# Middle pass of a four-layer convolution block: blur by half-size matmuls at the corners, two transposes moved from TensorE to DMA, and a new order of the slot

## The diff under test

The blur works on both halves of the output together (`blur_pair`): for f, two full matmuls, one for each half from its own half of the input, and then two of 64 rows by 64 columns, which bring what each half gets from the four image rows of the other that touch it; they lie in opposite corners of the array. Then the same for q. The mask above the threshold (`over`) and the normalised third image (as its fp16 high and low part) are turned by DMA transposes, where TensorE turned them before. The high and low part of the third image are now made before the turn, in SBUF. Its normalisation comes in two halves and writes its output in another order (w before k). The convolution of tile t-2 stands behind the second and the third pair of the blur, where it stood behind the first and the third. VectorE's statistics of its output come one slot later. The exponential writes over the variance, and the order of the work in ScalarE's and VectorE's slots is new (ScalarE's is left out below). The core of the diff:

```diff
-        x3hat = sb("p2_x3hat", [P, FEAT])
+        x3hat = sb("p2_x3hat", [P, W, CH])
...
-        weight = sb("p2_weight", [P, 4, UNIT])
...
+        over_rows = sb("p2_over_rows", [P, C, 2, P], F16)
+        x3_hi, x3_lo = sb("p2_x3_hi", [P, W, CH], F16), sb("p2_x3_lo", [P, W, CH], F16)
...
+        def part_of(rows, g):
+            return rows[:, :, CH // GROUPS * g:CH // GROUPS * g + CH // GROUPS]
...
+                    for o in range(2):
+                        sp.dma_start_transpose(out=over_rows[:, :, o, :], in_=flat(over[:, o])).then_inc(over_in, 16)
...
+                    for out, rows in ((x3T_hi, x3_hi), (x3T_lo, x3_lo)):
+                        sp.dma_start_transpose(out=out[:], in_=rows[:].rearrange("p w k -> p (w k)")).then_inc(x3T_in, 16)
...
+            def blur_pair(t, it, cg):
+                u = 4 * it + 2 * cg
+                top, low = slice(0, P // 2), slice(P // 2, P)
+                m = [flat(part(mask, t.place(2), cg, h)) for h in range(2)]
+                s = [flat(part(sq, it, cg, h)) for h in range(2)]
                 pe.wait_ge(mask_done if it else mask_in, t.times(4, 2 * cg + 2))
+                for o in range(2):
+                    need(pe, fsq_done, t.times(8, u + o - 1))
+                    need(pe, diff_done, t.times(8, u + o - 1))
+                    nc.tensor.matmul(f_ps[o][:], blur[:, o, P * o:P * o + P], m[o], start=True, stop=False, skip_group_check=True)
+                nc.tensor.matmul(f_ps[0][low], blur[top, 1, P // 2:P], m[1][top], start=False, stop=True,
+                                 tile_position=(0, P // 2), skip_group_check=True).then_inc(f_done, 1)
+                nc.tensor.matmul(f_ps[1][top], blur[low, 0, P:P + P // 2], m[0][low], start=False, stop=True,
+                                 tile_position=(P // 2, 0), skip_group_check=True).then_inc(f_done, 1)
                 pe.wait_ge(sq_done[it], t.times(2, cg + 1))
+                for o in range(2):
+                    need(pe, var_done, t.times(8, u + o - 1))
+                    nc.tensor.matmul(q_ps[o][:], blur[:, o, P * o:P * o + P], s[o], start=True, stop=False, skip_group_check=True)
+                nc.tensor.matmul(q_ps[0][low], blur[top, 1, P // 2:P], s[1][top], start=False, stop=True,
+                                 tile_position=(0, P // 2), skip_group_check=True).then_inc(q_done, 1)
+                nc.tensor.matmul(q_ps[1][top], blur[low, 0, P:P + P // 2], s[0][low], start=False, stop=True,
+                                 tile_position=(P // 2, 0), skip_group_check=True).then_inc(q_done, 1)
...
+                if exists(t + 3, tiles):
+                    pe.wait_ge(mask_in, t.times(4, n + 13))
+                elif exists(t - 1, tiles):
+                    pe.wait_ge(y3_done, t.times(4, n - 3))
+                if n == 0:
+                    pe.wait_ge(x3T_in, t.times(32, 32))
...
+                cur, nxt, old = (exists(t + k, tiles) for k in (0, 1, -2))
+                if cur:
+                    blur_pair(t, 0, 0)
+                if nxt:
                     pe.wait_ge(xhat_done, t.times(1, 2))
                     for j in range(4):
+                        if exists(t - 3, tiles):
+                            pe.wait_ge(y3_done, t.times(4, j - 11))
                         else:
                             need(pe, mask_in, t.times(4, j + 1))
                         for k in range(CG):
+                            c = CG * (j // 2) + k
+                            last = nc.tensor.transpose(ps[j][:, P * k:P * k + P], xhat[:, HW * c + P * (j % 2):HW * c + P * (j % 2) + P], ident)
                         last.then_inc(tr_mask, 1)
                 if cur:
+                    blur_pair(t, 0, 1)
                 if old:
+                    conv(t - 2, 0)
+                    conv(t - 2, 1)
+                if cur:
+                    blur_pair(t, 1, 0)
+                if old:
+                    conv(t - 2, 2)
+                    conv(t - 2, 3)
+                if cur:
+                    blur_pair(t, 1, 1)
...
-                act.activation(weight[:, u % 4, :], var[:, u % 4, :], ACT.Exp, scale=-10.0).then_inc(weight_done, 1)
+                act.activation(var[:, u % 4, :], var[:, u % 4, :], ACT.Exp, scale=-10.0).then_inc(weight_done, 1)
...
+            def normalise_x3(t, half):
+                need(act, x3_lo_done, t.times(4))
+                act.wait_ge(rooted[1], t.times(1, 1))
+                for g in (2 * half, 2 * half + 1):
+                    act.activation(part_of(x3hat, g), group(x3[:], g).rearrange("p (k w) -> p w k", w=W), ACT.Identity,
+                                   bias=shift[1][:, g:g + 1], scale=rstd[1][:, g:g + 1]).then_inc(x3hat_done, 1)
+            def high_x3(t):
+                need(act, x3T_in, t.times(32))
+                need(act, x3_lo_done, t.times(4))
+                for g in range(GROUPS):
+                    act.wait_ge(x3hat_done, t.times(4, g + 1))
+                    act.activation(part_of(x3_hi, g), part_of(x3hat, g), ACT.Copy).then_inc(x3_hi_done, 1)
...
+                dve.scalar_tensor_tensor(step[:, u, :], var[:, u % 4, :], 1.0, step[:, u, :], ALU.min, ALU.mult).then_inc(step_done, 1)
+            def x3_low(t, g):
+                dve.wait_ge(x3_hi_done, t.times(4, g + 1))
+                need(dve, x3T_in, t.times(32))
+                dve.tensor_tensor(part_of(x3_lo, g), part_of(x3hat, g), part_of(x3_hi, g), ALU.subtract).then_inc(x3_lo_done, 1)
...
+                cur, nxt, prv, far, old = (exists(t + k, tiles) for k in (0, 1, -1, 2, -3))
                 f = t + 2
                 if cur:
+                    weighted(t, 0, 0, 0)
                     differences(t, 0, 0, 1)
                     weighted(t, 0, 0, 1)
                 if old:
+                    dve.wait_ge(y3_done, t.times(4, -8))
+                    need(dve, st_stored, t.times(16, -48))
                     for c in range(C):
                         dve.bn_stats(y_st[:, c, :], y3[:, :, H * c:H * c + H])
                     dve.drain()
                     for c in range(C):
                         last = dve.bn_aggr(y_mv[:, c, :], y_st[:, c, :])
                     last.then_inc(y3_stats, 1)
+                if nxt:
+                    for j in range(4):
+                        dve.wait_ge(tr_mask, t.times(4, j + 5))
+                        dve.tensor_scalar(flat(part(mask, (t + 1).place(2), j // 2, j % 2)), ps[j][:], 0.0, 1.0,
+                                          ALU.max, ALU.min).then_inc(mask_in, 1)
+                if cur:
+                    differences(t, 0, 1, 0)
+                if prv:
+                    need(dve, x3_stored, t.times(16, -16))
+                    need(dve, x3hat_done, t.times(4, -4))
+                    dve.wait_ge(over_in, t.times(32))
+                    for j in range(2):
+                        at = slice(FEAT // 2 * j, FEAT // 2 * j + FEAT // 2)
+                        dve.tensor_tensor(x3[:, at], over_rows[:].rearrange("p c o b -> p (c o b)")[:, at],
+                                          xs[:, (t - 1).place(4), at], ALU.add).then_inc(x3_done, 1)
+                if cur:
+                    differences(t, 0, 1, 1)
+                    weighted(t, 0, 1, 0)
+                    weighted(t, 0, 1, 1)
+                if prv:
+                    dve.wait_ge(x3_done, t.times(2))
+                    norm_stats(t - 1, 1, x3[:])
+                if far:
+                    dve.wait_ge(x2_done, f.times(1, 1))
+                    norm_stats(f, 0, xs[:, f.place(4)])
+                if cur:
+                    differences(t, 1, 0, 0)
                     differences(t, 1, 0, 1)
                     weighted(t, 1, 0, 0)
                     weighted(t, 1, 0, 1)
                     threshold(t, 0)
+                if cur:
+                    differences(t, 1, 1, 0)
                 if prv:
                     for j in range(4):
                         x3_low(t - 1, j)
                 if cur:
+                    differences(t, 1, 1, 1)
                     weighted(t, 1, 1, 0)
                     weighted(t, 1, 1, 1)
+                    threshold(t, 1)
                 if nxt:
                     differences(t + 1, 0, 0, 0)
```

More of the change, by code:

```diff
@@ L777, in pass_2 @@
         over_done = sem("p2_over")
-        tr_over = sem("p2_tr_over")
+        over_in, turn_clear = sem("p2_over_in"), sem("p2_turn_clear")
         x3_done = sem("p2_x3_done")
         x3hat_done = sem("p2_x3hat_done")
-        tr_x3, x3_hi_done, x3_lo_done = sem("p2_tr_x3"), sem("p2_x3_hi"), sem("p2_x3_lo")
+        x3_hi_done, x3_lo_done = sem("p2_x3_hi"), sem("p2_x3_lo")
+        x3T_in = sem("p2_x3T_in")
         conv_done, y3_done = sem("p2_conv"), sem("p2_y3_done")
@@ L806, in slot @@
                 g = t + 4
+                if exists(t - 1, tiles):
+                    sp.wait_ge(over_done, t.times(2))
+                    sp.sem_inc(turn_clear, 1)
+                    need(sp, x3_done, t.times(2, -2))
```

(130 more changed lines are left out.)

44 lines of the change are left out of this document (10 added, 34 removed).

## What the kernel has to compute

```python
def blur(m):  # 7x7 Gaussian, sigma 1.5, each channel by itself, zero padding 3
    return conv(m, kern, padding=3, groups=C)

def layer2(x):
    mask = clip(x, 0, 1)
    for _ in range(2):
        filtered = blur(mask)
        local_var = maximum(blur(mask * mask) - filtered * filtered, 0)
        edge_weight = exp(-10 * local_var)
        mask = edge_weight * filtered + (1 - edge_weight) * mask
    return (mask > 0.5).astype(x.dtype)

x = x + tt_matvec(gn(x), core0, core1, core2) + tt_bias     # layer 0
x = x + relu(batch_norm(conv3x3(gn(x), L1_lin_w)))          # layer 1
x = x + layer2(gn(x))                                       # layer 2
x = x + relu(batch_norm(conv3x3(gn(x), L3_lin_w)))          # layer 3
    # gn: 4 groups of 2 channels, per image; batch_norm: over all images, with gamma and beta
```

## The kernel as it stood

| | |
|---|---|
| measured time, median of 3 | 6383.02 us |
| profiled execution, its own time | 6383.04 us |
| its span | 6381.2 us |
| TensorE busy over the span | 90% |
| VectorE, ScalarE, GpSimd busy over the span | 55%, 42%, 32% |
| granted clock, mean over the span | 0.953 of full speed |

### Profiler output for the unedited kernel

The page is one execution under the profiler, slowest core; times in us unless marked ns, Lnnn a source line. Parts: engine busy times, 40 slices in busy tenths (PEclk is TensorE's granted clock), DMA queues, the critical chain, the costliest instruction groups (busy, mean ns, idle before and its releaser), DMA issues. The chain is left out here.

```text
span 6381.2 us, 86337 instructions
## 1 busy us (share of the span) xinstructions
PE 5740.4 (90%) x28328; PEld 3036.1 (48%) x28328; DVE 3528.0 (55%) x7485; ACT 2658.0 (42%) x4163; POOL 2030.0 (32%) x2127
## 2 busy tenths in 40 slices
PE   7999999999999999999959999999999999997000
PEld 4454444544454444544435555555555555554000
DVE  5333333333333333333338888888888888886333
ACT  3111111111111111111127777777777777774777
POOL 2343333333333333333323333333333333331000
PEclk9999999999999999999979999999999999998555
DMA  2444444443444434443432333333333333321999
GB/s 55 100 106 119 107 99 103 115 114 100 99 107 119 106 100 103 116 113 100 100 117 96 109 106 108 110 106 106 106 106 106 106 106 106 106 94 78 419 425 404
DMA packets 658451, 813.03 MB, mean 127 GB/s; under 512 B 575480, under 2 KB 575736, under 8 KB 576120
## 3 DMA queue, kind: packets, MB, share of 16 engines
q1 hardware_dynamic: 658176, 809.32, 40.7%
HBM read 338.38 MB, written 336.59 MB: 106 GB/s over the span
## 5 line engine op out<-in xcount | busy, mean ns | idle before, releaser
L557 PE MATMUL p_tt<-tt_hi,p_xT_hi 128*128 128x512 f16 x4096 | 1553.5, 379 | 25.6 <-DMA p_xT_lo<-p_x_lo 19.7
L557 PE MATMUL p_tt<-tt_lo,p_xT_hi 128*128 128x512 f16 x4096 | 1553.4, 379 | 0.0
L557 PE MATMUL p_tt<-tt_hi,p_xT_lo 128*128 128x512 f16 x4096 | 1553.3, 379 | 0.0
L646 DVE SCALAR_TENSOR_TENSOR p_x<-p_tt,p_x 128x512 f32<-128x512 f32 x256 | 177.1, 692 | 1477.5 <-PE p_tt L557 1477.5
L590 ACT ACTIVATE p_x_hi<-p_hat 128x512 f16<-128x512 f32 x256 | 161.6, 631 | 1939.3 <-DVE p_hat L664 1928.1
L890 PE MATMUL p_f<-p_mask,p_blur 128*128 128x512 f32 x2048 | 966.6, 594 | 1.0 <-ACT p_fsq L984 1.0
L896 PE MATMUL p_q<-p_sq,p_blur 128*128 128x512 f32 x2048 | 962.4, 592 | 1.1 <-ACT p_sq L1000 1.1
L852 POOL TENSOR_TENSOR p_mask<-p_mask,p_step 128x512 f32<-128x512 f32 x256 | 327.0, 1278 | 1351.3 <-DVE p_step L1116 1349.5
L557 PEld LDWEIGHTS p_tt<-tt_hi,p_xT_hi 128*128 128x128 f16 x4096 | 401.0, 98 | 508.4 <-DMA p_xT_lo<-p_x_lo 20.0
L557 PEld LDWEIGHTS p_tt<-tt_hi,p_xT_lo 128*128 128x128 f16 x4096 | 401.0, 98 | 483.6 <-issue 1.1
L557 PEld LDWEIGHTS p_tt<-tt_lo,p_xT_hi 128*128 128x128 f16 x4096 | 401.0, 98 | 475.5 <-issue 1.1
(11 more groups left out here) (119 smaller groups left out, 9019.8 us busy)
## 6 DMA issues: line engine op xcount, KB each, us to landing
x_rows<-p_x SPq DMA_DIRECT2D x128, 1024.0 KB, 6.3
y_rows<-p_y SPq DMA_DIRECT2D x128, 1024.0 KB, 4.0
p_y<-y_rows SPq DMA_DIRECT2D x128, 1024.0 KB, 7.2
p_x<-x_rows SPq DMA_DIRECT2D x128, 1024.0 KB, 7.5
p_x<-in_x_dram SPq DMA_DIRECT2D x64, 1024.0 KB, 8.5
out_dram<-p_relu SPq DMA_DIRECT2D x64, 1024.0 KB, 9.1
p_xT_hi<-p_x_hi SPq DMA_TRANSPOSE x256, 2.4
p_xT_lo<-p_x_lo SPq DMA_TRANSPOSE x256, 2.5
```

The lines of the kernel that those rows point to most:

```text
L557: last = nc.tensor.matmul(tt_ps[n % 2][:], a[:, k, :], group(b[:, k, :], n), start=(k == 0 and i == 0), stop=(k == BLOCKS - 1 and i == 2))
L646: dve.scalar_tensor_tensor(group(x1[:], g).rearrange("p (n k) -> p n k", k=W), tt_ps[g % 2][:].rearrange("p (k n) -> p n k", k=W), 1.0 / T ...
```

## Forecast, written ahead of the run

TensorE was taken to bound the middle pass at 39.4 us a tile; its work falls to 34.2, 2.5 idle makes about 36.7, 2.7 less, 173 us over 64 tiles: 6210 us, between 6090 and 6320 in 8 cases of 10.

## Timing with the edit

New time over old: 1.0775, so slower.

The change makes the kernel slower: 6878.63 us (median of four runs, 6872.16 to 6884.4) against 6383.48 us of the kernel before, a ratio of 1.0775 (95% interval 1.0756 to 1.0793).

The account below looks back on a forecast made before the run.

Parts of the forecast that it names:

- The work taken from TensorE: Middle pass: turning `over` and the third image goes from TensorE to DMA, saving about 2.8 us a tile.
- The gain at the corners: Blur's f and q pairs: only one corner record overlaps; saves 3.4 us a tile, less about 1 us for array switching.
- The new idle time: End of the slot: TensorE idles some 2.5 us while VectorE takes the third image's low parts between two differences.
- The strongest way to the other side: Blur: corners do not overlap, switching costs 4 us a tile, plus 2.5 us idle: about 6610 us; slower had chance 0.12.

## Review

### Why the prediction was wrong

The forecast was a gain of 173 us, to 6210 us (6090 to 6320), and the change cost 495.

**The main cause.** The blur by pairs keeps TensorE and the other engines waiting for one another, in queues that were not ordered for it. It makes f of both halves in both banks before any result of the pair is out. In the kernel before, one half went f, q, then the other f, q: while VectorE was freeing a bank, TensorE had the q of the same half to do, and ScalarE and VectorE had the finished f to work on. With pairs, TensorE starts the first f and stops at the second bank; when it gets it, the other engines in turn wait until both f are done: with the pairs alone put into the kernel before, TensorE waited 6.6 us a tile for VectorE to free the banks of f, and ScalarE up to 5.7 us for f. Put into the kernel before without its corners, at the same TensorE work, the pairs' order raised the time from 6385 to 6908 us; with the corners it took 6695. With the blur of full matmuls put back, the kernel after fell from 6879 to 6598 us; this is still 216 more than the kernel before, and that part is the rest of the change. In the kernel after, TensorE waits 9.1 us a tile at the banks of f and at the convolution, and its clock is at half speed behind some of the waits, another 4.5 us in one slot of the trace.

The new orders of the queues are the other half of the cause. With GpSimd's mask update alone put ahead of the norm factors the kernel after took 6583 us, and with the last square and difference alone put ahead of the third image's high and low parts 6650. With both, and no normalisation between two squares of f, it took 6392 with the pairs. Without the pairs the same three orders brought it from 6598 to 6404. So most of the rest of the loss is these orders, and in queues ordered for them the pairs cost nothing.

**The work taken from TensorE: right.** The turns of the mask above the threshold and of the third image left it, DMA did them in 3.3 to 5.0 us each (medians from issue to landing), and the waits view shows no engine waiting for them.

**The gain at the corners: near in size, by luck.** The forecast let only one record of one corner overlap one of the other, 3.4 us a tile, less 1 us for switching between the full array and the corners, a price that no row had shown. The records of the two corners come in turn and start together, so the corners ran wholly side by side, 1.0 us for the two instead of 1.72, or 5.8 us a tile. The Trainium skill, TensorEngine Tiling (Array Packing), section Tiling Modes, says that different tiles can load weights and multiply in parallel, and the trace agrees. But the four full records before the corners took 1.92 us in q and 2.16 in f, where four took 1.72 before; in f a part of that was a wait for the second bank. Net, a pair of f and q takes 6.08 us instead of 6.88, 3.2 us a tile by the timeline, and 3.3 by the kernel before with the pairs' order, with and without corners (6695 against 6908 us); 2.4 were forecast. Both terms were too small, and their errors took each other off. TensorE's work came to some 33.5 us a tile, where 34.2 were forecast.

**The new idle time: the step that failed.** The forecast named one wait of TensorE of 2.5 us a tile, at the end of the slot behind the low parts of the third image. It is there, with 2.8 us. But the forecast took VectorE's 33 us of work as close to the limit only, and did not ask at each of the four pairs who frees the banks, and when. Measured were 9.1 us of waits a tile. In one slot of the trace there are four more: 0.9 us at the convolution, 1.0 us at f in the third pair, and 2.4 and 1.7 us at the last pair.

**The clock: not in the forecast.** It took all work at full speed. The mean granted clock fell from 1.00 to 0.89 in the middle pass, and in one slot half speed cost about 4.5 us.

**The strongest way to the other side: right in direction, wrong in kind.** It had corners that do not overlap, 4 us of switching a tile and the same 2.5 us of waits, and 6610 us. The corners did overlap, and the switch cost about 0.2 us in q, not half a us; the loss was in waits and clock, and the time was larger, 6879 us.

**Even mended, TensorE's gain finds no taker.** With three orders mended the kernel takes 6392 us with corners and 6404 with full matmuls, so the 3.3 us a tile saved on TensorE are worth 12 us in all, not clear of noise. VectorE is then busy 34.8 us of a tile's 39.4, where the forecast had 33, and waits 3.7 us for exponentials. Eight products a tile, at 926 ns instead of 689, make 1.9 us of the growth. That VectorE's chain sets the period there is read from the traces and not shown; no run made VectorE's work smaller.

### What to carry to other kernels

Before work is taken from the engine that is always busy, ask of each of its steps who frees the buffer that it needs next and what it has to do meanwhile: two banks used in turn, with other work between, hid a chain of three engines here that the same two banks filled at once did not, until the other queues were ordered for it. When the order of results changes, walk through the other engines' queues in that order, as an urgent small step behind an unhurried one costs the whole wait. And look at what the second busiest engine needs with its own waits: it can bound the gain.

### What was not expected of the hardware

- Waits of a few microseconds can cost more than themselves: behind the wait of 2.43 us f still ran at full speed, but behind the next, of 1.67 us, and that of 2.82 us its two records took 2.04 and 2.05 us instead of 1.08, and the granted clock was 0.50 in the stretch from 4537.41 to 4541.29 us.
- VectorE's product of two float32 tiles in SBUF took 926 ns on average with the orders mended, and 689 ns in the kernel before. One of them took 1.51 us, from 4502.84 us on, while GpSimd added two tiles in SBUF (2.37 us from 4501.44 on). Of the 406 products from 3600 to 5600 us, the 101 that overlapped such an addition took 1644 ns on average, and the other 305 took 688, none over 694; in the kernel after none overlapped one, and their mean is 690 ns. The Trainium skill, GPSIMD Engine Reference, section Specifications, says that GpSimd shares its SBUF interfaces with VectorE and contends with VectorE's instructions that have two SBUF inputs; these rows agree.
- ScalarE's normalisation took 1247 ns for 512 elements when it read them with a step of 16 elements and wrote them in runs of 32, and 806 ns in the kernel before, where both sides are contiguous. The runs are hardly the reason: the high parts, which ScalarE reads and writes in the same runs, took 620 ns. No run changed the reads alone. The group in the kernel after, from 4100 to 5100 us:

```profile
L1007 ACT ACTIVATE p_x3hat<-p_x,p_shift,p_rstd 128x512 f32<-128x512 f32 x88 | 105.4, 1247 | 0.0
```
